# A recommendation tower on one core: table loads issued later, the dot-product blocks interleaved evenly, and the tables' leading bits masked by a two-tensor operation

## The edit

On the queue of loads, each of the nine broadcasts of ids becomes a load of its own; tables 5 to 8 and the second pair's ids are issued after groups of tile 0's gathered rows have landed, and the ids of tiles 1 to 15 are loaded after table 4. In TensorE's list, in the loop's odd tiles and in the last two tiles, transposes, lookups and layers stand between the four dot-product blocks, and `layer2` waits for each chunk of the hidden layer by itself; VectorE's and ScalarE's lists follow this order (ScalarE's part is left out here). VectorE's masking of the leading bits is a `tensor_tensor` with a broadcast word in place of a `tensor_scalar` with a constant.

```diff
...
 NG = len(GROUPS)
 assert GROUPS[-1][1] == F
 
-IDS = [(0, 1), (1, 3), (3, 5), (5, 7), (7, 9)]
-
 HEAD = 1 + N0
 BANKS = 2
 GRAMS = 4
...
 def turn_no(t, g):
 
     return t * NG + g + min(t + 1, 2)
-
-
-def ids_group(o):
-    return next(k for k, (a, b) in enumerate(IDS) if a <= o < b)
 
 
 def pick_no(i, o):
...
         w1d = weights[:, ZC * H1:(ZC + 1) * H1]
         w2s = weights[:, (ZC + 1) * H1:(ZC + 1) * H1 + C1 * H2].rearrange("k (c n) -> k c n", c=C1)
         tables_s = [weights[:, k * ROW:(k + 1) * ROW] for k in range(STAGES)]
+        mask = sb("mask", [P, 1], U32)
         b1s = sb("b1s", [P, C1], F32)
         w3s = sb("w3s", [P, H2], F32)
         b2s = sb("b2s", [P, H2], F32)
...
         ids_in = [sem(f"ids_in{k}") for k in range(2)]
         rows_in = [[sem(f"rows_in{u}_{g}") for g in range(NG)] for u in range(2)]
         early_in = [sem(f"early_in{u}") for u in range(2)]
-        ids_b_in = [sem(f"ids_b_in{k}") for k in range(len(IDS))]
+        ids_b_in = [sem(f"ids_b_in{k}") for k in range(NS)]
         staged_in = sem("staged_in")
         zt_in = sem("zt_in")
         table_in = [sem(f"table_in{o}") for o in range(NS)]
...
         row_i_done = sem("row_i_done")
         row_id_done = sem("row_id_done")
         gram_zero = sem("gram_zero")
+        mask_done = sem("mask_done")
         w1d_done = sem("w1d_done")
         leading_done = sem("leading_done")
         low_done = sem("low_done")
...
             def load_ids(k, tiles):
                 sp.dma_start(idx[:, tiles, :], ids_fetched[:, tiles, :]).then_inc(ids_in[k], 16)
 
-            def load_ids_b(i, k):
-
-                h = slice(*IDS[k])
-                sp.dma_start(ids_b[:, h, :], ids_selected[h, i * N:(i + 1) * N]
-                             .rearrange("(a t) n -> a t n", a=1).to_broadcast([P, h.stop - h.start, N]))\
-                    .then_inc(ids_b_in[k], 16)
+            def load_ids_b(i, o):
+
+                sp.dma_start(ids_b[:, o, :], ids_selected[o:o + 1, i * N:(i + 1) * N].to_broadcast([P, N]))\
+                    .then_inc(ids_b_in[o], 16)
 
             def load_dense(i):
                 sp.dma_start(staged[:, 0, :], dense_t[:, i * N:(i + 1) * N]).then_inc(staged_in, 16)
...
                 if o >= STAGES:
                     sp.wait_ge(low_done, o - STAGES + 1)
                 sp.dma_start(tables_s[o % STAGES], padded[o]).then_inc(table_in[o], 16)
+
+            def after_rows(u, g):
+
+                sp.wait_ge(rows_in[u][g], 16 * GROUP_SIZES[g])
 
             load_ids(0, slice(0, 1))
             load_ids_b(0, 0)
             load_table(0)
             load_ids_b(0, 1)
             load_table(1)
+            load_ids_b(0, 2)
             load_table(2)
-            load_ids_b(0, 2)
-            load_ids(1, slice(1, NT))
+            load_ids_b(0, 3)
+            load_ids_b(0, 4)
             load_table(3)
             load_dense(0)
             load_table(4)
-            load_table(5)
-            sp.wait_ge(onehot_done, IDS[0][1])
-            load_ids_b(1, 0)
-            load_table(6)
-            sp.wait_ge(onehot_done, IDS[1][1])
-            load_ids_b(1, 1)
-            load_table(7)
-            sp.wait_ge(onehot_done, IDS[2][1])
-            load_ids_b(1, 2)
-            load_ids_b(1, 3)
-            load_table(8)
-            load_ids_b(1, 4)
+            load_ids(1, slice(1, NT))
+            after_rows(0, 1)
+            for o in range(N0):
+                sp.wait_ge(onehot_done, o + 1)
+                load_ids_b(1, o)
+            after_rows(0, 3)
+            for o in range(N0, NS):
+                load_table(o)
+                load_ids_b(1, o)
 
             sp.wait_ge(low_done, NS)
             sp.dma_start(weights[0:ZK, 0:ZC * H1].rearrange("k (c n) -> k c n", c=ZC),
...
                 if i + 1 < NP:
                     sp.wait_ge(staged_taken, staged_no(2 * i + 1))
                     load_dense(i + 1)
-                if i + 2 < NP:
-                    for k in range(2):
-                        sp.wait_ge(onehot_done, pick_no(i + 1, IDS[k][1] - 1) + 1)
-                        load_ids_b(i + 2, k)
+                for o in range(4 if i + 2 < NP else 0):
+                    sp.wait_ge(onehot_done, pick_no(i + 1, o) + 1)
+                    load_ids_b(i + 2, o)
                 if i == 0:
                     sp.wait_ge(turned, turn_no(1, -1) + 1)
                 else:
                     sp.wait_ge(hidden, i * C1)
                 load_zt(i)
-                if i + 2 < NP:
-                    for k in range(2, len(IDS)):
-                        sp.wait_ge(onehot_done, pick_no(i + 1, IDS[k][1] - 1) + 1)
-                        load_ids_b(i + 2, k)
+                for o in range(4, NS if i + 2 < NP else 4):
+                    sp.wait_ge(onehot_done, pick_no(i + 1, o) + 1)
+                    load_ids_b(i + 2, o)
             sp.wait_ge(yt_done, 1)
             sp.dma_start(out.rearrange("(t p) a -> t (p a)", p=P), yt[:, :]).then_inc(y_out, 16)
             sp.wait_ge(y_out, 16)
...
             def layer2(t, ps=mlp_bank):
 
                 i, u = t // 2, t % 2
-                pe.wait_ge(hidden_taken, (i + 1) * C1)
                 for c in range(C1):
+                    pe.wait_ge(hidden_taken, i * C1 + c + 1)
                     m = pe.matmul(ps, h1[:, c, u * P:(u + 1) * P], w2s[:, c, :],
                                   start=(c == 0), stop=(c == C1 - 1))
                 m.then_inc(second, 1)
...
                 layer1_in_turn(i - 1, 2)
                 turn_rows(t + 1, 3)
                 pick(i + 1, 3)
+                turn_rows(t + 1, 4)
                 layer1_in_turn(i - 1, 3)
-                turn_rows(t + 1, 4)
 
                 gram_blocks(t + 1, 0)
                 turn_rows(t + 2, 0)
                 turn_pairs(t)
                 pick(i + 1, 4)
+                turn_rows(t + 2, 1)
                 gram_blocks(t + 1, 1)
-                turn_rows(t + 2, 1)
                 pick(i + 1, 5)
-                gram_blocks(t + 1, 2)
                 turn_rows(t + 2, 2)
                 pick(i + 1, 6)
+                gram_blocks(t + 1, 2)
+                turn_rows(t + 2, 3)
+                layer2_in_turn(t - 2)
+                pick(i + 1, 7)
                 gram_blocks(t + 1, 3)
-                pick(i + 1, 7)
-                turn_rows(t + 2, 3)
+                turn_rows(t + 2, 4)
                 pick(i + 1, 8)
-                layer2_in_turn(t - 2)
-                turn_rows(t + 2, 4)
                 layer2_in_turn(t - 1)
 
             i, t = NP - 1, NT - 2
...
             gram_blocks(t, 3)
             turn_rows(t + 1, 2)
             turn_rows(t + 1, 3)
+            turn_rows(t + 1, 4)
             pe.wait_ge(pick_taken, pick_no(i + 1, 0))
             layer1(i - 1, 2, ps=spare[1])
-            turn_rows(t + 1, 4)
+            gram_blocks(t + 1, 0)
             pe.wait_ge(hidden_taken, (i - 1) * C1 + 1)
             layer1(i - 1, 3)
-            gram_blocks(t + 1, 0)
+            gram_blocks(t + 1, 1)
             turn_pairs(t)
-            gram_blocks(t + 1, 1)
+            pe.wait_ge(hidden_taken, (i - 1) * C1 + 2)
+            layer2(t - 2, ps=spare[0])
             gram_blocks(t + 1, 2)
             gram_blocks(t + 1, 3)
-            pe.wait_ge(hidden_taken, (i - 1) * C1 + 2)
-            layer2(t - 2, ps=spare[0])
+            layer2(t - 1, ps=spare[1])
             turn_pairs(t + 1)
-            layer2(t - 1, ps=spare[1])
             layer1(i, 0)
             pe.wait_ge(second_taken, t - 1)
             layer1(i, 1, ps=spare[0])
...
             layer1(i, 2, ps=spare[1])
             pe.wait_ge(hidden_taken, i * C1 + 1)
             layer1(i, 3)
+            pe.wait_ge(hidden_taken, i * C1 + 2)
             layer2(t, ps=spare[0])
             layer2(t + 1, ps=spare[1])
             pe.wait_ge(scored, NT)
...
             def make_onehot(i, o):
 
                 k = pick_no(i, o)
-                dve.wait_ge(ids_b_in[ids_group(o)], 16 * (i + 1 if o < N0 else i))
+                dve.wait_ge(ids_b_in[o], 16 * (i + 1 if o < N0 else i))
                 if k >= RING:
                     dve.wait_ge(picked, k - RING + 1)
                 for c in range(CHUNKS):
...
                 if before >= 0:
                     dve.wait_ge(high_done, before + 1)
                     dve.wait_ge(low_done, before + 1)
-                dve.tensor_scalar(cut.bitcast(U32), table.bitcast(U32), LEADING, None, ALU.bitwise_and)\
+                dve.tensor_tensor(cut.bitcast(U32), table.bitcast(U32), mask[:, 0:1].to_broadcast([P, ROW]),
+                                  ALU.bitwise_and)\
                     .then_inc(leading_done, 1)
                 dve.wait_ge(leading_done, o + 1)
                 dve.tensor_tensor(parts[:, o, 1, :], table, cut, ALU.subtract).then_inc(low_done, 1)
...
                 dve.scalar_tensor_tensor(h2[:, u, :], h2[:, u, :], 0.0, w3s[:, :], ALU.max, ALU.mult,
```

(27 more changed lines are left out.)

## The computation

```python
e = jnp.stack([tbl_0[ids[:, 0]], tbl_1[ids[:, 1]], ..., tbl_25[ids[:, 25]]], axis=1)
combined = jnp.concatenate([dense_output[:, None, :], e], axis=1)          # (2048, 27, 128)
interactions = jnp.einsum('bfd,bgd->bfg', combined, combined)
z = jnp.concatenate([dense_output, interactions[:, iu, ju]], axis=1)       # pairs f < g
h = jnp.concatenate([z, dense_output], axis=1)                             # 607 columns
h = jnp.maximum(h @ W_top1 + b_top1, 0.0)                                  # 607 x 512
h = jnp.maximum(h @ W_top2 + b_top2, 0.0)                                  # 512 x 256
y = h @ W_top3
```

## The kernel as it stood

| | before |
|---|---|
| median of 3 runs | 581.52 us (576.19 to 583.84) |
| profiled execution, its own time | 577.84 us |
| span in the trace | 576.0 us |
| TensorE matmul busy | 401.9 us (70%) |
| VectorE busy | 244.8 us (42%) |
| GpSimd busy | 276.1 us (48%) |
| ScalarE busy | 160.8 us (28%) |
| granted TensorE clock, mean | 0.843 |

### Profiler output for the unedited kernel

One profiled execution on the slowest core, in us unless ns is written; L12 is line 12 of the kernel. 1 busy time (PEld: TensorE's weight loads), 2 busy tenths in 40 slices (PEclk: granted clock), 3 DMA queues, 4 the chain that ended last, 5 costly groups with the idle time before them and its releaser, 6 DMA issues.

```text
span 576.0 us, 13482 instructions
## 1 busy us (share of the span) xinstructions
PE 401.9 (70%) x5897; PEld 347.9 (60%) x5897; DVE 244.8 (42%) x678; ACT 160.8 (28%) x286; POOL 276.1 (48%) x287
## 2 busy tenths in 40 slices
PE   2560018864587677867976687886888778879987
PEld 2450007853476566756865576675777667769865
DVE  6933005552434356333625436423554336345241
ACT  2313003222222324231511333123232314224611
POOL 6777743536644545354654545355353546430000
PEclk9866557885589999897988979878878789888989
DMA  6791111731222312043131422143130431110000
GB/s 194 234 181 50 53 36 26 214 87 43 55 64 62 75 40 75 24 84 56 36 67 44 74 51 75 34 60 79 30 75 24 83 57 46 34 42 3 2 12 2
DMA packets 23862, 37.17 MB, mean 65 GB/s; under 512 B 5901, under 2 KB 17565, under 8 KB 23804
## 3 DMA queue, kind: packets, MB, share of 16 engines
q1 hardware_dynamic: 14844, 17.95, 15.3%
q0 software_dynamic: 8960, 18.37, 11.6%
HBM read 36.28 MB, written 0.01 MB: 63 GB/s over the span
## 4 chain that ended last, share of the span: by engine, by line
PE 64%; issue 25%; POOL 3%; another core or an unknown queue 3%; ACT 2%; DMA 1%; DVE 1%; DVEq 0%
PE pick_ps L350 25%; PE gram_ps L325 14%; PE mlp_ps L361 8%; PE turn_ps L311 7%; PE mlp_ps L378 4%; PE mlp_ps L363 2%; POOL rows L282 2%; PE pick_ps L378 2%; PE pairs_ps L336 1%; ACT feat L636 1%; PE pick_ps L361 1%; DMA rows<-tbl,idx 1%; DVE onehot L512 1%; POOL zt L282 1%
## 5 line engine op out<-in xcount | busy, mean ns | idle before, releaser
L282 POOL DMA_INDIRECT rows<-tbl,idx x272 | 267.4, 983 | 235.9 <-PE turn_ps L311 167.1
L512 DVE TENSOR_SCALAR onehot<-ids_b,row_id 128x256 fp32r<-128x256 int32 x544 | 164.1, 374 | 108.3 <-PE pick_ps L350 87.7
L325 PE MATMUL gram_ps<-feat 128*27 128x27 f32 x4096 | 89.7, 196 | 136.8 <-issue 125.0
L350 PE MATMUL pick_ps<-onehot,parts 128*128 128x256 f32 x1088 | 175.0, 323 | 13.5 <-DVE parts L528 10.2
L350 PEld LDWEIGHTS pick_ps<-onehot,parts 128*128 128x128 f32 x1088 | 162.4, 227 | 14.8 <-issue 13.9
L325 PEld LDWEIGHTS gram_ps<-feat 128*27 128x27 f32 x4096 | 64.4, 108 | 168.3 <-issue 157.2
L656 ACT ACTIVATE gram<-gram_ps 128x216 f32<-128x216 f32 x64 | 22.5, 351 | 196.7 <-PE gram_ps L325 169.0
L311 PE MATMUL turn_ps<-ident,rows 128*128 128x128 f32 x272 | 54.1, 322 | 16.7 <-DMA rows<-tbl,idx 12.3
L636 ACT ACTIVATE feat<-turn_ps 128x512 f32<-128x512 f32 (+1 forms) x82 | 51.3, 629 | 28.2 <-PE turn_ps L311 17.2
L538 DVE STREAM_TRANSPOSE z<-gram 128x864 f32<-128x864 f32 x16 | 17.3, 1079 | 94.4 <-ACT gram L656 94.4
L629 ACT ACTIVATE staged<-pick_ps 128x256 f32<-128x256 f32 x68 | 26.1, 384 | 109.9 <-PE pick_ps L350 85.4
(11 more groups left out here) (37 smaller groups left out, 124.1 us busy)
## 6 DMA issues: line engine op xcount, KB each, us to landing
ids_b<-ids_selected SPq DMA_DIRECT2D x30, 256.0 KB
weights<-padded SPq DMA_DIRECT2D x9, 512.0 KB, 4.9
rows<-tbl,idx POOLq DMA_INDIRECT x272
ids_b<-ids_selected SPq DMA_DIRECT2D x8, 128.0 KB
staged<-dense_t SPq DMA_DIRECT2D x8, 128.0 KB
zt<-dense_t SPq DMA_DIRECT2D x8, 128.0 KB
weights<-w_pairs SPq DMA_DIRECT2D x1, 702.0 KB
h<-w_dense SPq DMA_DIRECT2D x2, 256.0 KB
```

The source lines that it names most:

```text
L282: pool.indirect_dma_start(to, None, tables[table], bass.IndirectOffsetOnAxis(ap=idx[:, t, n:n + 1], axis=0))\
L325: m = pe.matmul(gram_ps[s * SUB:s * SUB + F, c % 2, j * F:(j + 1) * F], feat[:, u, p, :], feat[:, u, p, :], start=True, stop=True)
L350: m = pe.matmul(pick_ps[:, k % 2, 0:N], parts[:, o, q, c * D:(c + 1) * D], onehot[:, k % RING, c, :], start=(c == 0 and q == 0), stop=(c = ...
L512: t = dve.tensor_scalar(onehot[:, k % RING, c, :], ids_b[:, o, :], row_id[:, c:c + 1], None, ALU.is_equal)
```

## On the chip

The kernel now needs 1.4% more time.

| | before | changed |
|---|---|---|
| median of 10 runs | 579.99 us (575.29 to 584.47) | 590.35 us (584.0 to 599.47) |
| ratio | | 1.0141, 95% interval 1.0084 to 1.0198 |
| profiled execution, its own time | 577.84 us | 597.78 us |
| granted TensorE clock, mean | 0.843 | 0.825 |
| TensorE matmul / GpSimd busy | 401.9 / 276.1 us | 407.1 / 270.6 us |

The changed kernel is 1.4% slower; a gain of 2% had been forecast.

The account below looks back on a forecast made before the run. It saw TensorE held by waits for gathered rows and by instruction issue gaps (125.0 us in dot products). Sum: 581.5 - 3 (start) - 8 (loop) - 3 (end) + 2 (mask) = 569.5; predicted 569 us, 8 in 10 between 550 and 582.

Parts of the forecast that it names:

- The loop, 8 us forecast as a gain: Steady loop, odd tiles: spreading dot-product blocks wins only gaps where instruction supply stood full, about a tenth of 88.6 us.
- The start, 3 us forecast as a gain: Tile 0: deferred loads win back 6 to 8 of 12.3 us waiting for rows; 3 us net after a longer crawl.
- the mask, 2 us as a loss: VectorE at the start: two-tensor form costs 1.23 against 0.721 us, nine times, 4.6 us; half delays the start, 2 us lost.
- An earlier crawl: First dot-product block: slow matmuls while GpSimd issues gathers at unchanged pace; starting earlier mostly lengthens this, leaving 3 us net gain.
- The end, 3 us forecast as a gain: Last tiles: spreading 115 and 77 dot products with a 2.32 us gap, and starting layer 2 per chunk, saves about 3 us.
- The strongest way to the other side: First block: deferred loads and gathers meet, lengthening its crawl by half, 18 us, to about 587 us; slower was given 0.08.

## Review

### Why the prediction was wrong

**The main cause.** The change made the kernel 1.4% slower (590.35 against 579.99 us in the medians, 1.014 in the ratio) because its new order in the loop's odd tiles puts dot-product blocks into GpSimd's bursts of indirect gathers. While GpSimd issues gathers, and for 1 to 1.5 us after them in the blocks shown, TensorE's instructions come slowly: some 40 of a block's 64 short matmuls go at once, and the rest a few every 0.7 to 1.4 us. A transposition of the rows of four tables frees their buffers and sets off a burst of four gathers, 5 us long. The new order does two transpositions ahead of the second block, in place of one, and the second of them right ahead of it; this block went from 2.78 to 7.31 us, the four blocks of an odd tile from 12.1 to 16.3 us, and the tile from 31.8 to 34.7 us. With the old order in odd tiles put back, and all else changed, the kernel took 0.998 of the time before (0.992 to 1.004); with the new order alone it took 1.025 (1.017 to 1.033).

**The loop, 8 us forecast as a gain.** This is the step that failed. The prediction assumed that instructions arrive at a given pace, so that an even spread of the blocks could only use the supply better. Where GpSimd gathers, the pace isn't given: it falls beside each burst. The prediction had seen this at the start ("crawled for as long as GpSimd went on issuing gathers", and a block in 0.74 us once they were over; in the trace the gathers were over by 80.6 us and the crawl at 86.3 us), but didn't carry it into the loop, where it matters how far a block stands behind the transposition that sets off the gathers. From 120 us on, the issue gaps ahead of dot-product matmuls went from 88.6 to 104.0 us instead of falling by 8 us. The kernels with the old order have 88.6, 93.3 (new mask alone) and 97.1 us (old order put back), those with the new order 104.0 and 108.7 us (order alone). The assumption does fit where no gathers run: with them left out from tile 4 on, the kernel before kept 15.6 us of issue gaps and the changed kernel 2.3 us, and the changed kernel was ahead, 411.12 against 440.83 us. These two differ by the whole change, but they part in the odd tiles, with 18.3 against 23.0 us. So there was a gain in the loop, but the bursts of gathers, put at nothing in the sum, cost more.

**The start, 3 us forecast as a gain, and the mask, 2 us as a loss.** Each was about nothing, and the working of neither is borne out. The prediction counted 36.4 us of issue gaps in the first dot-product block (32.7 us of them lie in it) and 6 to 8 of 12.3 us of waiting for rows as won by the deferred loads. The wait did go, but with the new mask alone it was 0.8 us already, so that the deferred loads took it away isn't shown. An earlier crawl was to be mostly a longer one; it wasn't longer (16.0 us of issue gaps in a lookup of tile 0 and 17.3 us in the dot products, against 36.4 us), but a wait of 22.8 us for ScalarE came in, and the first block's copy still started at 86.8 us. In all eight kernels it started between 86.8 and 89.6 us; what sets this, the runs don't show. The mask was priced rightly, 1.25 to 1.27 us against 0.72 us, but no delay came of it: with the new mask alone the time was 0.997 (0.993 to 1.001) of the time before. That the sum of these two terms was near the truth is luck.

**The end, 3 us forecast as a gain.** From the first copy of tile 13's blocks on the kernels took 58.3 and 58.6 us. The 2.32 us gap inside the last blocks went, but one of 1.39 us, and waits of 0.95 us each for VectorE's ordering of the pairs and for its copy behind it, came in its place. With the old order put back in odd tiles the same new end took 56.0 us, and the old end took 56.9 us with the new mask alone and 57.6 us with the new order alone; a gain of 1 to 2 us may be in it, which single traces can't tell from chance.

**The strongest way to the other side** gave about 587 us, close to the measured time, and had the loads and gathers meet in the first block and lengthen its crawl. That didn't happen (issue gaps in the dot products of the first 110 us: 36.4 us before, 17.3 us after); the number is luck, since the loss came for another reason and in another place.

**What stays open.** The runs show that TensorE's instructions come slowly beside GpSimd's gathers, and that plain loads of as many rows by ScalarE's queue do no such thing: 418.78 us, with blocks of 0.74 us. Which part of a gather does it, and by what path, they don't show. Nor was it tried to move single transpositions, so the share of the second block alone isn't measured.

### What to carry to other kernels

Where an engine idles with nothing to wait for but its next instruction, lay the other engines' timelines beside these gaps before pricing a new order: here they stood under GpSimd's bursts, and an order that evens out TensorE's work made them longer. Look too whether a packet of the instruction queue moves inside such a gap: here gaps with one and gaps beside gathers answered to the new order in opposite ways. A stage that frees a buffer also triggers its refill; ask what runs in the microseconds behind it. An effect seen once, at the start, is to be applied to every place where its cause recurs.

### What the runs showed of the hardware

- GpSimd's gathers slow TensorE's supply of instructions. A block of 64 matmuls took 9.25 us beside six gathers (5.72 us of GpSimd's time in 9.20 us); with the gathers from tile 4 on left out, the changed kernel's issue gaps in the dot products fell from 121.3 to 14.6 us and nearly all its blocks from there on took 0.74 us. Plain loads of rows on ScalarE's queue left them at 0.74 us, in 39 of 40 blocks.
- There is a second kind of gap, with GpSimd idle: in the kernel before without late gathers, the third block of tile 5 stood still for 3.00 us, and a 16 KB packet of the instruction queue moved within that time. The Trainium skill's page "Runtime: NRT & Kernel Launch", section "Instruction fetch mechanics", has fetching hidden because dispatch is slower than the refill. This trace disagrees, as far as a packet inside a gap speaks for late fetching: such gaps sum to 12.7 us from 120 us on. In the crawl beside gathers no such packet moved for 9 us, so that fetching is late there isn't shown.
- The cost of gathers spreads beyond the gaps: without those of tiles 4 to 15, the same matmuls were busy for 327.8 instead of 407.1 us, at a mean granted clock of 0.892 instead of 0.825.
- A masking operation of one tensor and a constant on VectorE (0.68 to 0.74 us) was followed by a longer GpSimd gather in six of nine cases, 1.55 to 1.65 us instead of 0.95 us, which began some 0.5 us after the mask had ended. With two tensors (1.27 us) the gathers beside the first four masks took 0.94 to 0.95 us, but later ones up to 1.97 us. The Trainium skill's page "SBUF — State Buffer", section "SBUF: two separate sides", says that a VectorE operation in a two-port mode keeps GpSimd from writing descriptors; whether that is what this trace shows stays open, as the longer gathers don't overlap the mask.
- In the changed kernel GpSimd issued nothing from 55.2 to 61.96 us and no DMA moved from about 56.4 to 61 us, while ScalarE's copy waited for a lookup that TensorE had ended by 47 us. After that all engines went on within some microseconds. The kernel with the new mask alone shows the same stop of GpSimd (55.0 to 62.0 us), the one with the new order alone has it later (78.7 to 85.4 us). No run explains this.
